# A graph layer on one core: node rows in the same step as the edges, 23 groups spilled, 11 message blocks held, two more extra scatter groups

### What is the reference?

```python
h = relu(layernorm(x))                                # every node row
z = concat([h[src], h[dst], edge_attr], axis=-1)      # every edge, 160 values
m = sigmoid(z @ W_f + b_f) * softplus(z @ W_s + b_s)
message = segment_sum(m, src, 100000)                 # scatter-add
mean, var = message.mean(0), ((message - message.mean(0)) ** 2).mean(0)
out = x + h + (message - mean) * rsqrt(var + 1e-5) * gamma + beta
```

### What does the change do?

The node rows of group g are treated in the step of the edges of group g (`SKEW` from 4 to 0), so there are 49 steps with nodes, and three more that only drain the edges. 23 groups of y are spilled in place of 19, which leaves 64 rows fewer of `y_kept` in SBUF and makes room for 11 message buffers in place of 9. POOL scatters an extra group also in the middle of the gathers of groups 46 and 48, so three groups are left after the last gather in place of five.

```diff
-SKEW = 4
+SKEW = 0
 STEPS = GROUPS + SKEW
+DRAIN = 3
-SPILL = 19
+SPILL = 23
-CATCH_UP = (24, 32, 40)
+CATCH_UP = (24, 32, 40, 46, 48)
...
-M_BUFS = 9
+M_BUFS = 11
...  # in the programs of VectorE and ScalarE
-            for u in range(STEPS - LAST + 1):
+            for u in range(GROUPS - LAST + DRAIN):
                 step(Group(ITERS, u), False)
...  # TensorE
-            run_groups(pe, step, 3)
+            run_groups(pe, step, DRAIN)
```

### What did one profiled run look like?

One profiled execution on the slowest core, in us unless ns is written; L12 is line 12 of the kernel. 1 busy time (PEld: TensorE's weight loads), 2 busy tenths in 40 slices (PEclk: granted clock), 3 DMA queues, 4 the chain that ended last, 5 costly groups with the idle time before them and its releaser, 6 DMA issues. The chain is left out here.

```text
span 1107.0 us, 11608 instructions
## 1 busy us (share of the span) xinstructions
PE 620.0 (56%) x2864; PEld 419.9 (38%) x2864; DVE 714.5 (65%) x1474; ACT 478.7 (43%) x1165; POOL 687.8 (62%) x596
## 2 busy tenths in 40 slices
PE   0305655463635473645663736653536636789978
PEld 0203543342424362523542524542424536633322
DVE  2202666575656695756775657865657866789879
ACT  0103646363544574544663546563636725500000
POOL 6773787878778778777878788878786620000000
PEclk9999776767767676667667567667677658989989
DMA  9954334343333343232333232323232349959999
GB/s 332 397 181 172 65 83 104 62 105 73 92 83 82 96 109 82 64 65 44 65 65 62 47 65 42 84 47 62 48 61 41 66 135 397 420 209 419 426 427 378
DMA packets 78298, 162.13 MB, mean 146 GB/s; under 512 B 39755, under 2 KB 46251, under 8 KB 69675
## 3 DMA queue, kind: packets, MB, share of 16 engines
q1 hardware_dynamic: 27947, 98.94, 24.1%
q0 software_dynamic: 40768, 19.31, 14.6%
q10 hardware_dynamic: 9536, 43.43, 9.7%
HBM read 93.87 MB, written 67.75 MB: 146 GB/s over the span
## 5 line engine op out<-in xcount | busy, mean ns | idle before, releaser
L385 POOL DMA_INDIRECT xg<-in_x_dram,ids x392 | 377.4, 963 | 120.8 <-issue 113.1
L398 POOL DMA_INDIRECT msgs_dram<-comb,target x196 | 309.3, 1578 | 89.7 <-issue 57.9
L697 ACT ACTIVATE comb<-bank_c 128x256 f32<-128x256 f32 x49 | 18.8, 384 | 336.5 <-remote 308.2
L750 PE MATMUL bank_c<-ident,eas 128*128 128x128 f32 x49 | 21.0, 428 | 247.5 <-ACT comb L697 174.9
L562 DVE TENSOR_TENSOR msg<-gate,soft 128x256 f32<-128x256 f32 x49 | 20.9, 427 | 191.8 <-ACT gate L660 98.2
L792 PE MATMUL bank_c<-msg,same 128*128 128x64 f32 x980 | 138.9, 305 | 10.0 <-ACT same L690 6.2
L792 PEld LDWEIGHTS bank_c<-msg,same 128*128 128x128 f32 x980 | 135.2, 222 | 10.8 <-ACT same L690 6.6
L502 DVE SCALAR_TENSOR_TENSOR not_later<-ps_src,own,upto 128x128 f32<-128x128 f32 x196 | 67.1, 346 | 110.0 <-remote 110.0
L781 PEld LDWEIGHTS ps_v<-w_z,z_t 128*128 128x128 f32 x392 | 92.9, 325 | 48.2 <-issue 48.2
L690 ACT ACTIVATE same<-same,one_col 128x512 f32<-128x512 f32 x196 | 107.6, 550 | 1.6
L750 PEld LDWEIGHTS bank_c<-ident,eas 128*128 128x128 f32 x49 | 8.8, 180 | 258.6 <-issue 258.3
(11 more groups left out here) (106 smaller groups left out, 992.6 us busy)
## 6 DMA issues: line engine op xcount, KB each, us to landing
m_buf<-msgs_dram SPq DMA_DIRECT2D x38, 1024.0 KB, 21.0
xn<-in_x_dram SPq DMA_DIRECT2D x48, 512.0 KB
out_dram<-m_buf ACTq DMA_DIRECT2D x20, 1024.0 KB, 10.1
msgs_dram<-zeros SPq DMA_DIRECT2D x11, 1536.0 KB
y_spill_dram<-y_kept ACTq DMA_DIRECT2D x19, 512.0 KB
y_kept<-y_spill_dram SPq DMA_DIRECT2D x9, 1024.0 KB, 20.9
msgs_dram<-zeros ACTq DMA_DIRECT2D x5, 1536.0 KB
xg<-in_x_dram,ids POOLq DMA_INDIRECT x392
```

The source lines that it names most:

```text
L385: pool.indirect_dma_start(xg[:, n % G_SLOTS, 2 * j + c, :], None, x, bass.IndirectOffsetOnAxis(ap=ids[:, c, n * TILES + j:n * TILES + j + ...
L398: pool.indirect_dma_start(msgs, bass.IndirectOffsetOnAxis(ap=target[:, n % UNROLL, j:j + 1], axis=0), comb[:, n % UNROLL, j, :], None, com ...
```

### How fast was the old version?

| | before |
|---|---|
| median of 3 runs | 1113.82 us (1113.23 to 1115.87) |
| profiled execution: time, span | 1109.73 us, 1107.0 us |
| busy: PE, DVE, ACT, POOL | 620.0, 714.5, 478.7, 687.8 us |
| POOL gathers L385, scatters L398 | 392 x 963 ns, 196 x 1578 ns |
| last gather issued, stage two's first load | 837.5 us, 903.5 us |
| second pass over the blocks starts (DVE L1103) | 977.9 us |
| DMA in all | 162.13 MB, mean 146 GB/s |

### What did the forecast say?

The prediction took stage one as bound by POOL's instruction issue between about 108 and 838 us, its loop pace unchanged. It summed 1113.8 + 4 - 1 - 3 = 1114, and predicted 1113 us, 8 in 10 within 1102 to 1123.

### Faster or slower?

The edit cost 0.65% of the run time.

| | before | changed |
|---|---|---|
| median of 14 runs each | 1112.94 us | 1119.73 us |
| ratio of the times, 95% interval | | 1.0065 (1.005 to 1.008) |
| profiled execution: time, span | 1109.73, 1107.0 us | 1118.31, 1116.6 us |
| first scatter goes out | 108.04 us | 114.06 us |
| last gather goes out | 837.50 us | 860.03 us |

The change made the kernel 6.8 us slower, where practically no change was forecast. The table says where, for one profiled execution of each: 8.1 us more until stage two begins, and 1.5 us more in it. That makes 9.6 us, more than the 6.8 us between the medians, since the profiled execution of the kernel before was one of its faster ones (1109.73 us, with 1109.10 to 1115.87 us for the 14).

What follows compares the result with a forecast made beforehand.

Steps and rivals of the forecast that it cites:

- The start: Until the first scatter: node loads and spill stores, 2 to 3 MB more during clearing, 5 to 8 us, put at +4 us.
- The tail: End of stage one: later last gather, shorter draining steps, last scatter about where it was, node work ending earlier; -1 us.
- Its first half: Two scatter groups (2 x 7.4 us) before the last gather's end: rows at about 862 instead of 841 us, VectorE about +10 us.
- without node work in the draining steps I expect 29 to 31: End of stage one, from VectorE's start on the last gathered rows to the last combined group: 29 to 31 us, before 39.2.
- up to 2 us: End of stage one: node work that ran to 902.75 us ends earlier, which frees up to 2 us.
- Stage two: The kernel's second part: same bytes, the hole in DMA use stays, deeper buffers help; perhaps -3 us in all.
- The bytes: Stage two: two message blocks fewer are read again, but 2 MB more of y are, so its bytes stay the same.
- deeper buffers give perhaps -3 us: Stage two: deeper buffers were to save perhaps 3 us.
- The hole at the middle of stage two: Middle of stage two: DMA use at a share of 0.60 over 30 us, said to stay.

### Why was the prediction wrong?

The kernel went from 1112.94 to 1119.73 us, 0.65% slower; 1113 us was forecast, within 1102 to 1123. Two things make up most of it. The first is the two extra scatter groups at 46 and 48, put on POOL's queue ahead of the last gathers: with them taken out of the changed kernel the ratio to before fell from 1.0065 to 1.0035, and with them alone put into the kernel before it was 1.0033. The second is the node rows' new place in the step of their own edges, which makes the first scatter go out 6.0 us later (114.06 for 108.04); alone it gave a ratio of 1.0022, since it also shortens the end of stage one. Neither of the gains that were to pay for this came: the draining steps did not get 8 to 10 us shorter, and stage two did not get 3 us shorter.

**The start, forecast at +4 us by the traffic of node loads and spill stores.** The size was near, 6.0 us on the profile, but the mechanism is not borne out as told. Three extra loads of 0.5 MB at the same place, with data that nobody used, left the first scatter at 107.95 us and the time unchanged (1108.63 against 1108.82 us). The node rows moved alone, with their loads and spill stores, put it at 113.59 us. What differs beside the loads is that VectorE now has node rows already in the first step, does them first, and waits for them. Its timeline, in the changed kernel:

```profile
29.72 1.23 DVE L477 TENSOR_REDUCE row_sum<-xn 128x16 f32<-128x1024 f32 x1 [21.50 <-DMA xn<-in_x_dram]
...
32.13 0.68 DVE L488 TENSOR_REDUCE row_sum<-xg 128x8 f32<-128x512 f32 x1
```

and in the kernel before:

```profile
19.43 0.69 DVE L487 TENSOR_REDUCE row_sum<-xg 128x8 f32<-128x512 f32 x1 [10.78 <-DMA xg<-in_x_dram,ids]
```

That is 12.7 us at the first step. SyncE issues the last clearing writes only behind the edge load of group 4, which needs the edges of group 1 transposed. TensorE's record of that transposition and SyncE's timeline, in the changed kernel and then before:

```profile
62.14 0.42 PE L751 MATMUL bank_c<-ident,eas 128*128 128x128 f32 x1
...
100.17 0.35 SPq L327 DMA_DIRECT2D eas<-in_edge_attr_dram  x1
100.56 0.97 SPq L341 DMA_DIRECT2D msgs_dram<-zeros  x2
```

```profile
42.47 0.42 PE L750 MATMUL bank_c<-ident,eas 128*128 128x128 f32 x1
...
90.11 0.34 SPq L326 DMA_DIRECT2D eas<-in_edge_attr_dram  x1
90.49 0.96 SPq L340 DMA_DIRECT2D msgs_dram<-zeros  x2
```

The last writes go out 10.1 us later, the clearing lands last, and it has become what the first scatter waits for. Two links of this chain are not shown. Between the record of the transposition and the load lie 38.0 us in the changed kernel and 47.6 us before, and the profile names no engine for it ("remote"), so how the late first step becomes 10.1 us is open. And no run moved the order in the first step alone, or the spill stores alone: one store of 0.5 MB was issued at 102.98 us, among the last clearing writes, and part of the 6.0 us can be its.

That the delay reaches the end was assumed and is shown: ten small memsets in front of the first scatter of the kernel before, which put it off by 4.2 us, made the kernel 4.6 us slower (2.9 to 6.3).

**The tail, forecast at -1 us.** Its first half came out: the last gather was said to bring its rows at about 862 us, later than VectorE would otherwise ask for them, and VectorE started on them at 862.41. The number is partly luck: the terms named, two scatter groups of 7.4 us and 4 us at the start, added to the 841 us taken for the kernel before, make 860; the last gather went out 22.5 us later, 6.0 by the start, 14.8 by the two groups and 1.7 by a loop that took a little longer. And with the later start inside the 862 us, the sum seems to count it twice, here and as its own +4. The failed step is "without node work in the draining steps I expect 29 to 31" us from there to the last combined group. It took 39.0 us (901.42 less 862.41), practically the 39.2 us of before; so nearly all of the 10.8 us by which VectorE began later went through to the last scatter (10.5 us). In the other three profiles without node work in the draining steps (without the late scatters, with 9 blocks held, and with the node rows moved alone) it was 37.1, 36.4 and 36.6 us. So taking the node work out saved 0.2 to 2.8 us, where 8 to 10 were forecast: it was subtracted from a chain that it is hardly part of. In each draining step ScalarE makes the same-source matrices, TensorE combines with them, ScalarE copies the result, and only then makes the next ones. TensorE in the changed kernel:

```profile
874.49 4.48 PE L793 MATMUL bank_c<-msg,same 128*128 128x64 f32 x20
...
886.57 3.50 PE L793 MATMUL bank_c<-msg,same 128*128 128x64 f32 x20
...
895.79 4.53 PE L793 MATMUL bank_c<-msg,same 128*128 128x64 f32 x20 [4.77 <-ACT same L691]
```

The copies behind them came at 879.97, 891.07 and 901.42 us, steps of 11.1 and 10.4 us; before, with the node work in the same steps, at 869.14, 879.07 and 890.86 us, steps of 9.9 and 11.8 us. The granted clock took back about 1 us of what was saved, as far as these two profiles show: before, TensorE did the middle one in 2.40 us with a granted clock of 1.00, now in 3.50 us with 0.66; the first and the last took 4.47 to 4.53 us in both, with 0.50. The kernel before:

```profile
863.67 4.47 PE L792 MATMUL bank_c<-msg,same 128*128 128x64 f32 x20
...
876.15 2.40 PE L792 MATMUL bank_c<-msg,same 128*128 128x64 f32 x20
...
885.23 4.53 PE L792 MATMUL bank_c<-msg,same 128*128 128x64 f32 x20 [6.20 <-ACT same L690]
```

What the forecast got for the trailing node work, "up to 2 us", is in the table: stage two began 4.3 us after the record of the last scatter before, and 1.9 us after it now. On such records the Trainium skill, page "Perfetto Trace Analysis", section "DMA Instruction — SWDGE (GPSIMD)", says that the profiler ends them when the descriptors are made and not when the data has moved. The trace agrees: the program lets stage two begin only when the last scatter has landed, and its first load comes 1.9 us behind the end of that record.

**Stage two, forecast at -3 us.** The bytes were read rightly: two blocks fewer are read again, four spilled groups more. From its first load to the end it took 205.0 us in place of 203.5. The term that failed is "deeper buffers give perhaps -3 us", for which no row was given. Holding 9 blocks in place of 11, with 23 groups spilled in both, costs 4 us (1.0101 and 1.0065), but that run also reads 2 MB more, which is an estimated 4.9 us at 426 GB/s. With equal bytes no gain is seen: stage two took 205.0 us in both profiles with 11 held and 23 spilled, and 202.9 to 205.0 us in the five with 9 held and 19 spilled. By the ratios, the whole change without the late scatters stood at 1.0035 and the node rows alone at 1.0022, so spill and buffers together add 0.13%, within the intervals of the two. The hole at the middle of stage two stayed at a share of 0.60.

The sum: +4 -1 -3 was said. In the two profiled executions it is +6.0 for the start, +2.1 for the rest of stage one and +1.5 for stage two. The runs give, of the time before, 0.22% for the node rows with their later start and shorter end, 0.30% for the two late scatter groups, and the rest of the 0.65%, 0.13%, for spill and buffers.

### What carries over to other kernels?

Work that an in-order queue does early to have less at the end delays what stands behind it: before moving it, look whether the item that it passes is the one that the last chain starts from. Work taken out of a draining pipeline shortens it only by what lies on the chain from engine to engine; follow that chain step by step instead of subtracting busy time. And an engine that trails the bottleneck by a constant distance need not have slack, as VectorE had none here: delay the bottleneck's start a little in a run of its own, and see whether the end moves.

### What did the runs show of the hardware?

The 20 matmul records of one combination (128x128 by 128x64, f32) took 2.40 us where the granted clock was 1.00 and 4.47 to 4.53 us where it was 0.50, that is 2.4 and 1.2 GHz. In the stretches of 10 us around the last three combinations of the changed kernel it was 0.51, 0.83 and 0.50 of 2.4 GHz in the mean (columns: length, busy of PE, PEld, DVE, ACT, POOL, granted clock, DMA share, GB/s):

```profile
871.00:881.00 10.00, 8.41 (x41) 7.43 (x39) 6.01 (x19) 5.23 (x17) 2.80 (x2) 0.51 0.16 10
881.00:891.00 10.00, 7.21 (x41) 5.63 (x41) 2.84 (x14) 6.85 (x18) 6.19 (x4) 0.83 0.23 15
891.00:901.00 10.00, 5.23 (x25) 5.21 (x24) 0.99 (x5) 4.64 (x14) 6.19 (x4) 0.50 0.23 13
```

In a drain of a few steps such differences are as large as what taking the node work out saved, 0.2 to 2.8 us.

1.5 MB of extra loads at a time when clearing writes kept the DMA engines at 395 GB/s did not move the time (ratio 0.9994, 0.9985 to 1.0004) nor the first scatter (107.95 us for 108.04).

What stays open: in the steady loop ScalarE sat idle 7 to 10 us before most of its copies of a combined group, in both kernels, though TensorE's last record of that group, whose end is modelled, lay some 7 us back; the profile names no engine for it ("remote", 308.2 us in 37 waits before and 299.7 us in 35 in the changed kernel). At the start ScalarE and SyncE went on together only at 90.1 us before and 100.2 us in the changed kernel, though the DMA engines had gone quiet by then (25 GB/s from 80 to 88 us before, and from 76 to 88 us in the changed kernel). Since in the loop all engines keep POOL's pace, 17.6 to 17.8 us a group, these waits may be how the others are tied to it; no run tried it.
